# Quarter-wise first loads on two queues, a reordered first projection, and products of zeros on TensorE

**Trace summary.** One profiled execution on the slowest core, in us unless ns is written; L12 is line 12 of the kernel. 1 busy time (PEld: TensorE's weight loads), 2 busy tenths in 40 slices (PEclk: granted clock), 3 DMA queues, 4 the chain that ended last, 5 costly groups with the idle time before them and its releaser, 6 DMA issues.

```text
span 1161.9 us, 16453 instructions
## 1 busy us (share of the span) xinstructions
PE 1082.7 (93%) x5761; PEld 837.5 (72%) x5761; DVE 961.9 (83%) x1401; ACT 607.4 (52%) x1039; POOL 484.9 (42%) x379
## 2 busy tenths in 40 slices
PE   6999999999999999999999999999999999997155
PEld 2566666677787777788778787877888787785043
DVE  3688888972034998999899899989988998999995
ACT  1345555554436346645745564475457456553455
POOL 1277777775333244433324433442443244331331
PEclk9999999999999999999999999999999999998677
DMA  6436655623531430423234043313413331430001
GB/s 210 151 116 226 222 205 208 252 94 109 164 108 55 143 111 21 143 73 127 61 113 153 18 126 90 122 52 102 132 62 108 90 109 41 123 91 1 0 1 39
DMA packets 45051, 127.02 MB, mean 109 GB/s; under 512 B 4288, under 2 KB 21440, under 8 KB 43072
## 3 DMA queue, kind: packets, MB, share of 16 engines
q1 hardware_dynamic: 44128, 114.72, 31.0%
q10 hardware_dynamic: 864, 11.54, 2.6%
HBM read 117.86 MB, written 19.92 MB: 119 GB/s over the span
## 4 chain that ended last, share of the span: by engine, by line
DVE 58%; PE 22%; issue 9%; POOL 5%; ACT 4%; DMA 1%; DVEq 0%; POOLq 0%; ACTq 0%; SPq 0%
DVE tmp L2051 7%; PE lower L1172 6%; DVE tmp L2041 6%; PE lower L446 5%; DVE Sq L2043 5%; DVE tmp L2057 5%; DVE delta L2053 4%; PE bank L1172 4%; DVE stats L146 2%; PE lower L546 2%; DVE delta L2055 2%; DVE S L2059 2%; POOL state L720 2%; POOL rgn L729 2%; DVE newton L218 1%
## 5 line engine op out<-in xcount | busy, mean ns | idle before, releaser
L1866 POOL TENSOR_TENSOR a_lo<-whole,a_hi 128x512 fp32r<-128x512 f32 x128 | 181.9, 1439 | 268.4 <-ACT a_hi L1489 197.1
L1172 PE MATMUL lower<-b_hi,ring 128*128 128x512 f32 x512 | 193.5, 396 | 1.4 <-ACT a_hi L1489 1.4
L1172 PE MATMUL lower<-b_lo,ring 128*128 128x512 f32 x512 | 190.6, 390 | 1.7 <-POOL b_lo L1866 1.7
L1172 PE MATMUL lower<-a_hi,ring 128*128 128x512 f32 x496 | 186.3, 394 | 1.7 <-issue 1.7
L1172 PE MATMUL lower<-a_lo,ring 128*128 128x512 f32 x496 | 184.1, 389 | 0.2 <-POOL a_lo L1866 0.2
L1866 POOL TENSOR_TENSOR b_lo<-whole,b_hi 128x512 fp32r<-128x512 f32 x64 | 93.6, 1470 | 145.5 <-ACT b_hi L1489 145.5
L1472 ACT ACTIVATE S<-S 128x1024 f32<-128x1024 f32 x56 | 58.6, 1058 | 182.9 <-DVE S L2059 182.9
L1488 ACT ACTIVATE whole<-lower,hs 128x512 f32<-128x512 f32 x126 | 86.3, 685 | 76.7 <-PE lower L1172 74.8
L446 PE MATMUL lower<-wa,xT 128*128 128x512 f32 x240 | 112.3, 612 | 10.9 <-DMA wa<-wa_dram 8.0
L1172 PEld LDWEIGHTS lower<-b_hi,ring 128*128 128x128 f32 x512 | 96.1, 188 | 21.9 <-issue 1.8
L1172 PEld LDWEIGHTS lower<-b_lo,ring 128*128 128x128 f32 x512 | 96.0, 188 | 22.0 <-POOL b_lo L1866 2.3
(11 more groups left out here) (275 smaller groups left out, 2353.4 us busy)
## 6 DMA issues: line engine op xcount, KB each, us to landing
ring<-ffn_copy_dram SPq DMA_DIRECT2D x128, 512.0 KB, 3.6
look<-ffn_dram ACTq DMA_DIRECT2D x6, 1879.0 KB, 6.9
ffn_copy_dram<-ffn_dram SPq DMA_DIRECT2D x4, 2112.0 KB, 11.0
xT<-xT_dram SPq DMA_DIRECT2D x8, 512.0 KB, 7.9
rope<-rope_dram SPq DMA_DIRECT2D x8, 512.0 KB, 7.7
xtok<-x_dram SPq DMA_DIRECT2D x8, 512.0 KB, 3.8
x1in<-x_dram SPq DMA_DIRECT2D x8, 512.0 KB, 4.7
x1res<-x_dram SPq DMA_DIRECT2D x8, 512.0 KB, 3.3
```

The lines of the kernel that those rows point to most:

```text
L1172: ins = nc.tensor.matmul(out, a, b, start=(first and n == 0), stop=(last and n == len(pairs) - 1))
L1866: nc.gpsimd.tensor_tensor(lo[:, m, :], t["whole"][:, m % 4, :], hi[:, m, :].bitcast(F32), ALU.subtract).then_inc(lo_done, 1)
```

**Old kernel.**

| | us |
|---|---|
| median of 3 runs | 1162.82 (1160.6 to 1163.19) |
| profiled execution | 1163.83 |
| span of its trace | 1161.9 |

**Reference program.**

```python
# x: (4, 1024, 256); 8 heads of 32
Q, K, V = x @ W_Q, x @ W_K, x @ W_V          # per head
Q, K = xpos(Q), xpos(K, downscale=True)      # rotary embedding with scales
scores = (Q @ K.T) * decay_mask              # retention, gamma per head
Y = group_norm(scores @ V) * gn_weight + gn_bias
x = layernorm(x + (silu(x @ W_G) * Y) @ W_O)
x = layernorm(x + ffn(x))                    # ternary gated MLP, hidden 1024
x = layernorm(x + delta_rule_scan(x))        # over time, 8x8 states, tanh
x = layernorm(x + channel_mix(x))            # sigmoid gate, squared relu
```

**Change tried.** The first input tile and the weights are loaded in pieces: SyncE issues row 0 of the input, the `k = 1` quarters of the weights, and then rows 1 to 3 of the input in two pieces; ScalarE issues the `k = 0` quarters. The two semaphores of the centring become one. TensorE first multiplies a zeroed tile by itself six times (128x256 each, into bank 7), then makes the q/k products of rows 0 and 1, then their v/gate products, then rows 2 and 3 whole. Row 0 of chunk 1 waits for one read of each kind, that of row 0 of chunk 0, instead of four.

```diff
         def attention_sync(sp):
...
-            xT_load(0, 0)
+            sp.dma_start(xT[:, 0, :, 0:1], xT_d[:, :, 0:1, 0:P]).then_inc(first_in, 16)
             for n in range(2):
-                sp.dma_start(wa[:, :, n * 512:n * 512 + 512], wa_d[:, :, n * 512:n * 512 + 512]
-                             ).then_inc(wa_in[n], 16)
+                wa_load(sp, n, 1)
+            for k in range(KD):
+                sp.dma_start(xT[:, 0, k, 1:BATCH], xT_d[:, k, 1:BATCH, 0:P]).then_inc(xT_in[0], 16)
...
+        def wa_load(eng, n, k):
+            eng.dma_start(wa[:, k, n * 512:n * 512 + 512], wa_d[:, k, n * 512:n * 512 + 512]
+                          ).then_inc(wa_in[n], 16)
...
+            def busy_while_loading():
+                pe.wait_ge(state_done, 1)
+                zeros = state[:, 0].rearrange("p g e -> p (g e)")
+                for _ in range(6):
+                    nc.tensor.matmul(bank[7][:, 0:GROUPS * P], zeros[:, 0:P], zeros, start=True, stop=True)
+
+            def first_projects():
+                pe.wait_ge(first_in, 16)
+                pe.wait_ge(wa_in[0], 16 * KD)
+                product(0, 0, 0, 0)
+                pe.wait_ge(xT_in[0], 16 * KD)
+                product(0, 0, 1, 0)
+                pe.wait_ge(wv_centred, 2 * KD)
+                for b in range(2):
+                    product(0, 0, b, 1).then_inc(proj_done, 1)
+                for b in range(2, BATCH):
+                    product(0, 0, b, 0)
+                    product(0, 0, b, 1).then_inc(proj_done, 1)
+
             def project(n, parity, b):
                 if b == 0:
-                    pe.wait_ge(xT_in[parity], loaded(n, parity))
-                if not (isinstance(n, int) and n == 0):
-                    pe.wait_ge(turn_done, n * BATCH + b)
-                    pe.wait_ge(v_done, n * BATCH + b)
-                    pe.wait_ge(gate_done, n * BATCH + b)
...
+                    pe.wait_ge(xT_in[parity], loaded(n, parity) + (0 if parity else 16 * (KD - 1)))
+                read = 1 if isinstance(n, int) and n == 1 and b == 0 else n * BATCH + b
+                pe.wait_ge(turn_done, read)
+                pe.wait_ge(v_done, read)
+                pe.wait_ge(gate_done, read)
+                product(n, parity, b, 0)
+                product(n, parity, b, 1).then_inc(proj_done, 1)
...
-            for b in range(BATCH):
-                project(0, 0, b)
+            busy_while_loading()
+            first_projects()
             project(1, 1, 0)
...
         # ScalarE, before its first value_gate
+            for n in range(2):
+                wa_load(act, n, 0)
...
         # VectorE, before centre_values
-                dve.wait_ge(wa_in[1], 16)
+                dve.wait_ge(wa_in[1], 16 * KD)
```

More of the change, by code:

```diff
@@ L274, in build @@
         xT_in = [sem(top, f"xT_in{n}") for n in range(2)]
+        first_in = sem(top, "first_in")
         xtok_in = [sem(top, f"xtok_in{n}") for n in range(2)]
@@ L279, in build @@
         gate_done = sem(top, "gate_done")
-        wv_mean = sem(top, "wv_mean")
-        wv_done = sem(top, "wv_done")
+        wv_centred = sem(top, "wv_centred")
         gw_done = sem(top, "gw_done")
@@ L430, in attention_tensor, with product @@
         def attention_tensor(pe):
+            def product(n, parity, b, half):
+                for k in range(KD):
+                    ins = nc.tensor.matmul(banks_of(n, b)[half][:], xT[:, parity, k, b, :],
+                                           wa[:, k, half * 512:half * 512 + 512],
+                                           start=(k == 0), stop=(k == KD - 1))
+                return ins
+            def busy_while_loading():
[3 more added lines that the diff above has]
+                    nc.tensor.matmul(bank[7][:, 0:GROUPS * P], zeros[:, 0:P], zeros, start=True, stop=True)
@@ L449, in project @@
-                ins.then_inc(proj_done, 1)
+                    pe.wait_ge(xT_in[parity], loaded(n, parity) + (0 if parity else 16 * (KD - 1)))
[5 more added lines that the diff above has]
+                product(n, parity, b, 1).then_inc(proj_done, 1)
             def turn(n, parity, b):
@@ L768, in centre_values @@
                 w = wa[:, k, 2 * DIM:3 * DIM].rearrange("p (h e) -> p h e", e=HEAD)
-                nc.vector.tensor_reduce(v_mean[:, k, :], w, AX_X, ALU.add).then_inc(wv_mean, 1)
-                dve.wait_ge(wv_mean, k + 1)
+                nc.vector.tensor_reduce(v_mean[:, k, :], w, AX_X, ALU.add).then_inc(wv_centred, 1)
+                dve.wait_ge(wv_centred, 2 * k + 1)
                 nc.vector.scalar_tensor_tensor(out=w, in0=v_mean[:, k, :].unsqueeze(2).broadcast_to([P, HEADS, HEAD]),
                                                scalar=-1.0 / HEAD, in1=w, op0=ALU.mult,
-                                               op1=ALU.add).then_inc(wv_done, 1)
+                                               op1=ALU.add).then_inc(wv_centred, 1)
             def rotate(n, parity, b):
```

**After the run.** Change in run time: -0.43%.

The changed kernel takes 1157.48 us (median of 6 runs, 1155.99 to 1159.38) against 1163.01 us before (6 runs, 1160.6 to 1163.6). The ratio is 0.9957 with a 95% interval of 0.9945 to 0.9969: 5.0 us less by the ratio, 5.5 us by the medians. The forecast was 1157.2 us. By the interval of the ratio the gain lies between 3.6 and 6.4 us.

What follows compares the result with a forecast made beforehand. The prediction took the first 30 us as bound first by loads, then by TensorE. Its terms, 1.7 + 3.2 + 1.5 - 0.5 = 5.9 us, with 0.3 us perhaps lost later, gave 1157.2 us, range 1154.8 to 1160.8 us.

Steps and rivals of the forecast that it cites:

- The products of zeros raise TensorE's pace: First 16 matmuls on TensorE: products of zeros, run during the loads, take over the lower-clock stretch, gaining 3.2 us.
- The start of the first product: Kernel start: row 0's first product needs less input and weights, on two queues, and starts at 6.3 us, gaining 1.7 us.
- The rival that small pieces land later than the whole tile: First loads: 512-byte rows land later, clock drops, big loads collide with constants; start no earlier, 1165 us; no separate chance given.
- The waits in the new order: First projections: waits for row 1's input and VectorE's centring may end at 9 to 9.5 us, costing about 0.5 us.
- The wait before chunk 1's row: Before row 0 of chunk 1 on TensorE: the wait for VectorE to read row 3 goes, gaining 1.5 us.
- The shift through the rest: Attention stage onward, a chain without load waits: it shifts almost whole, with 0.3 us perhaps lost on the way.
- the sum of 5.9 us: First 30 us: total gain expected from start, pace and removed wait, less the new waits: 1.7 + 3.2 + 1.5 - 0.5.

**Why the prediction was right, and where its terms were off.**

**The main cause of the measured gain.** The first layer's start on TensorE is a serial piece that everything behind it waits for, and the change shortens it by 6.0 us: the projection of chunk 1's row 0 ends at 24.11 us and not 30.11. The store of chunk 4, at 216 us, comes 6.00 us earlier and an output store at 1036 us 5.90 us earlier. The time fell from 1163.01 to 1157.48 us. The largest part is that TensorE's first 16 matmuls of the projection take 7.17 us and not 10.04, as products of zeros take the slow stretch of its clock while the loads are in flight; the rest is the earlier start (1.4 us) and a removed wait (1.7 us).

A row here is one of the four sequences of the batch. Each has a q/k and a v/gate product of four matmuls, and the v/gate one needs weights from which VectorE has taken the mean (the centring).

In the runs this gain builds up in three steps, read at the end of chunk 1's row 0:

| kernel | row ends at, us | step, us | time as ratio to before (95%) |
|---|---|---|---|
| before | 30.11 | | 1 |
| quarters on two queues alone | 28.55 | -1.56 | 0.999 (0.998 to 1.0) |
| the order and the shorter wait added | 26.34 | -2.21 | 0.997 (0.9958 to 0.9981) |
| the zeros added (the whole change) | 24.11 | -2.23 | 0.9957 (0.9945 to 0.9969) |

The marks are from one trace each, and the intervals of neighbouring rows overlap, so the sizes of the single steps rest on the traces. The second step holds 0.5 us that is not the order's or the wait's: the first 16 matmuls, without zeros ahead of them in either, took 9.60 us in that trace and 10.08 us in the one above it, as the clock rose 5.0 us after the first of them in one and 6.0 us in the other.

**The products of zeros raise TensorE's pace.** The prediction gave them 3.2 us, for matmuls that ran at the lower clock. The mechanism was right: with the zeros taken away the first 16 matmuls took 9.60 us and not 7.17, with weight loads 0.86 us apart until about 11.5 us and 0.43 us after it. The term was too large: 9.60 to 7.17 is 2.4 us, and the row ended 2.23 us later from a start 0.1 us earlier. The 3.2 us compared 10.04 us with the 6.88 us of the next 16, but even with zeros ahead the first 16 take 7.12 to 7.17 us. The rest is the length of the slow stretch, which differed from trace to trace without zeros: 5.0 us here, 5.9 us in the kernel before, 6.0 us with the quarters alone. With 10.04 or 10.08 us in place of 9.60 the zeros would be worth 2.9 us.

The Trainium skill, TensorE: Matmul & The Clock Gate, in "What's actually happening", states that an idle TensorE runs at 1.2 GHz and a busy one at 2.4 GHz. The spacings of 0.86 and 0.43 us agree with this ratio of two.

**The start of the first product.** Predicted 1.7 us earlier, measured 1.4 us (8.02 to 6.63 us), because the loads land a little later than the estimated 6.3 us: in the other four traces with quarters the start was at 6.37 to 6.48 us. The size of this gain is less certain than it looks. With whole loads the first product began at 8.02, 8.16 and 7.02 us in three traces, so a single pair gives anything from 0.5 to 1.8 us. The other effect of the quarters is that the v/gate weights land 2.1 us earlier (7.11 for 9.21 us), so the centring is done at 8.77 us and not at 10.87; the prediction had it at 9 to 9.5 us. The rival that small pieces land later than the whole tile, with a start no earlier than before and 1165 us, did not come about.

**The waits in the new order.** Predicted: about 0.5 us lost, as row 1's input and the centring would end at 9 to 9.5 us. Nothing was lost: the first 16 matmuls ran without idle time from 6.57 us. The input held one weight load for 0.2 us more than usual, and the products ahead of it covered that; the centring ended at 8.77 us, while the two q/k products from 6.57 us on last until about 10.2 us. The prediction's own 6.3 us and 3.4 us of products, 9.7 us, would have covered the centring too. That no wait appears depends on the parts together. With the zeros alone, on the kernel before, TensorE ran fast but then waited 1.0 us for the centring, the row ended only 1.54 us earlier, and the time did not fall measurably (ratio 0.9998, 0.9987 to 1.0009). With whole loads in the changed kernel the v/gate products waited for the centring until 10.82 us, and the row ended 0.73 us later; with the rows in their old order it ended 0.35 us later.

**The wait before chunk 1's row.** Predicted 1.5 us; it is 1.7 us, the wait of 1.5 us and 0.24 us by which the eight matmuls after it are shorter when they follow without a gap (3.69 to 3.45). With the wait put back alone the row ended 1.43 us later in a run that had begun 0.2 us earlier.

**The shift through the rest.** Predicted: 0.3 us lost on the way. None was lost until 216 us, in the changed kernel or in the six experiments: each time the store of chunk 4 moved by what the row's end had moved, to 0.02 us. By the output store near 1040 us the shift of the changed kernel was 5.90 us, and in no experiment had it changed by more than 0.2 us.

**What the sum hid.** Predicted were 1.7 us at the start, 2.7 us in the first matmuls (3.2 for the pace less 0.5 for the waits) and 1.5 us at the end; the trace has 1.4, 2.9 and 1.7 us. The misses of 0.2 to 0.3 us cancel, and the closeness of the sum of 5.9 us to the 6.0 us at this point of the trace is partly luck. Inside the 2.7 us, 3.2 was too much for the pace and 0.5 too much for the waits. Undone singly, the zeros, quarters, wait and order move the row's end by 2.23, 0.73, 1.43 and 0.35 us, 4.7 us of the 6.0. Of the missing 1.3 us about 0.7 is that the trace with whole loads happened to start at 7.02 us and not at 8.0, and about 0.4 us that the other three began 0.1 to 0.2 us earlier than the changed kernel; both are estimates from the traces. That the parts overlap when they are undone is not shown. When they are made alone they do: the zeros without the quarters gave 1.54 us, as the centring then held TensorE.

**What stays open.** The zeros alone moved the row's end by 1.5 us and the time by nothing that can be shown; the interval reaches to 1.5 us. Likewise the whole change gave 5.0 us by the ratio and 6.0 us by the row's end, inside the interval. Why whole loads let the first product start at 7.02 us in one trace and at 8.02 and 8.16 us in two others is not shown, and neither is why the slow stretch differs in length between traces that begin alike.

**What to carry to other kernels.**

Look at the first microseconds as at any other stage: write down what the first instruction of the busiest engine needs, load just that first, and see what its second and third need. If TensorE is idle while the first loads run and its first matmuls stand in the trace at half the later pace, harmless products on a zeroed tile move that slow stretch ahead of the work, but only as far as the engines that feed it are fast enough: here they moved the end of the first projections by 2.2 us with the weights there in time and by 1.5 us without. Judge changes of one to two microseconds by a mark in the trace soon behind the edit, and use the time to see whether the end follows.

**What the runs showed of the hardware.**

The granted clock is printed as 1.00 in windows in which TensorE works at half its pace. The kernel before, windows of 8 to 14 and 14 to 18 us (window, its length, PE, PEld, DVE, ACT and POOL busy with their instructions, granted clock, DMA share, GB/s):

```profile
8.00:14.00 6.00, 5.98 (x7) 2.46 (x8) 1.59 (x4) 0.00 (x0) 0.00 (x0) 1.00 1.07 380
14.00:18.00 4.00, 4.00 (x11) 1.81 (x10) 2.04 (x4) 2.04 (x3) 0.00 (x0) 1.00 0.78 259
```

Seven matmuls in 6 us, then eleven in 4 us, both at 1.00. This is a matter of how the share is worked out, and the record of the clock is not at fault. The record kept with the trace is a list of changes. In all eight traces it begins with a rise to full, and what lies before that entry counts as 1.00. So the 1.00 that the table of the kernel before gives for 0 to 20 us hides the slow stretch. In the kernel before the rise stands at 13.94 us, where the spacing of the weight loads halves. The Trainium skill, TensorE: Matmul & The Clock Gate, in "Seeing it yourself", warns that the clock events in a profile can be unreliable on trn2; here the first event and the spacing agree in every trace.

| kernel | first matmul, us | clock rises, us | between, us |
|---|---|---|---|
| before | 8.02 | 13.94 | 5.9 |
| quarters alone | 6.42 | 12.41 | 6.0 |
| changed, without zeros | 6.43 | 11.45 | 5.0 |
| before, with zeros | 1.14 | 5.95 | 4.8 |
| changed | 1.14 | 6.82 | 5.7 |
| changed, with the wait for four reads | 1.14 | 4.99 | 3.8 |
| changed, rows in order | 1.14 | 4.89 | 3.7 |
| changed, with whole loads | 1.14 | 4.45 | 3.3 |

The rise follows TensorE's first matmul and no fixed time, but the distance varies by 2.7 us. The twelve instructions on zeros, the same in five kernels, took 5.49 us where the rise came last and 4.47 us where it came first. In the changed kernel's own trace the rise came after the zeros, within the first real product. The pace survived 1.8 us without work behind the zeros.

The last 120 us of a run differ from trace to trace. A block of twenty matmuls of the last layers, here in the chain of the kernel before and of the changed kernel without zeros, does not take the same time, and here the granted clock shows it (each block with the windows around it; windows of 9 us, and one of 2 us within the first):

```profile
1068.04 8.85 PE bank L1172 x20
```

```profile
1070.00:1072.00 2.00, 2.00 (x5) 1.13 (x4) 1.97 (x3) 0.72 (x2) 0.00 (x0) 0.50 0.00 0
1068.00:1077.00 9.00, 8.96 (x22) 4.92 (x23) 7.48 (x7) 4.20 (x9) 0.00 (x0) 0.81 0.00 0
```

```profile
1064.27 7.16 PE bank L1199 x20
```

```profile
1064.00:1073.00 9.00, 8.01 (x24) 4.48 (x24) 8.79 (x10) 5.84 (x13) 0.00 (x0) 1.00 0.00 0
```

It takes 8.85 us with 0.81 granted over its window and 7.16 us with 1.00, a difference of 1.7 us. The 0.81 is a mean of the two levels: from 1070 to 1072 us the clock stood at 0.50, 1.2 GHz, and from 1074 us at full. In the 8 us ahead of the block TensorE had been busy for 4.67 us. The block took 8.56 us in the changed kernel (0.84), 7.16 us with the zeros alone (1.00) and 8.64, 8.70, 8.85 and 8.85 us in the other four. Two of eight traces had the full clock there, and no part of the change goes with it. From the output store near 1040 us to the end of the span the eight runs took 118.0 to 119.7 us: this is where the span of the changed kernel gained 0.8 us more than its marks, and it is why single spans cannot rank changes of this size.
